# Comparisons of the record sort: eight per-slot operations with a scalar per partition in bf16 instead of one, and the node one-hot in four pieces

## The edit

The two comparisons of a group, each one operation on 8 slots with two tensors read (one with int32 and float32 inputs, 128x832, one with bf16 and int32 inputs, 128x1024), become 16 operations on one slot each, which compare a bf16 row with a float32 scalar per partition. A cast to float32 of the bucket numbers, one for four groups, is added to give those scalars. The node one-hot, one operation of 128x1024, becomes four of 128x256, and the waits on it count four times as far. The outputs and their types are the same.

```diff
--- before.py
+++ after.py
@@ -857,7 +857,7 @@
     s_ids, s_early, s_row = c.sems("r_ids_in", 2), c.sem("r_first_locals_in"), c.sems("r_rows_in", 2)
     s_bond, s_sc = c.sems("r_bonds_in", DEEP // QUAD), c.sems("r_scattered", DEEP // QUAD)
     s_hot, s_equal, s_read, s_pos = c.sem("r_hot"), c.sem("r_equal"), c.sem("r_positions_read"), c.sem("r_positions")
-    s_x, s_xv = c.sem("r_x_done"), c.sem("r_x_copied")
+    s_x, s_xv, s_bucket = c.sem("r_x_done"), c.sem("r_x_copied"), c.sem("r_own_buckets")
     QUADS, LONG, BOTH = DEEP // QUAD, LOOK * HALF // QUAD, BK + P
     TURNS_R = SLOTS // (LOOK * HALF)
     X_0, XV_0 = 2 * GRPS, 2 * QUADS
@@ -877,7 +877,9 @@
     junk = [beyond[:, top + n * BOTH:top + (n + 1) * BOTH] for n in range(2)] + [c.small[:, 80:80 + BOTH]]
     assert top + 2 * BOTH <= (NB + 1) * (XW - D)
     equal = c.blk_s[:, Q_COLS:Q_COLS + HALF * BOTH].rearrange("p (k b) -> p k b", k=HALF)
-    assert Q_COLS + HALF * BOTH <= S_COLS
+    top = Q_COLS + HALF * BOTH
+    bucket_f = c.blk_s[:, top:top + 2 * GRPS * HALF].bitcast(F32)
+    assert top % 2 == 0 and top + 2 * GRPS * HALF <= S_COLS
     posf = c.small[:, 0:DEEP].rearrange("p (q j) -> p q j", j=QUAD)
     pos = c.small[:, DEEP:2 * DEEP].bitcast(I32)
     index = c.small[:, 2 * DEEP:2 * DEEP + 1]
@@ -918,7 +920,7 @@
             sp.dma_start(c.blk_s[:, 0:Q_COLS], c.q_tables[2].to_broadcast([P, Q_COLS])).then_inc(s_tab, 16)
             sp.wait_ge(s_first, 4)
             for n in range(2):
-                sp.wait_ge(s_hot, n + 1)
+                sp.wait_ge(s_hot, 4 * n + 4)
                 load_rows(n, n)
             for k in range(2):
                 sp.wait_ge(c.s_copy[k], 16)
@@ -928,7 +930,7 @@
                 with sp.Fori(part * (TURNS_R // SPARTS), (part + 1) * (TURNS_R // SPARTS)) as i:
                     for g in range(LOOK):
                         u = i * LOOK + g
-                        sp.wait_ge(s_hot, u + 3)
+                        sp.wait_ge(s_hot, u * 4 + 12)
                         load_rows(u + 2, g % 2)
                         sp.wait_ge(s_sc[2 * (g % GRPS)], i * (2 * QUAD * 16) + g // GRPS * (QUAD * 16))
                         load_bonds(u, 2 * (g % GRPS))
@@ -952,19 +954,26 @@
             dve.wait_ge(s_first, 4)
 
             def mark(n, to):
-                nc.vector.tensor_scalar(hot_t[to], locals_[n], index, None, ALU.is_equal).then_inc(s_hot, 1)
+                for k in range(0, HALF, 2):
+                    nc.vector.tensor_scalar(hot_t[to][:, k:k + 2, :], locals_[n][:, k:k + 2, :], index, None,
+                                            ALU.is_equal).then_inc(s_hot, 1)
 
             def locate(i, g):
                 u, n, t = i * LOOK + g, g % 2, g // GRPS
-                bucket = ids[t][:, g % GRPS, 0, :].bitcast(I32)
                 dve.wait_ge(s_ids[t], 16 * i + 16)
-                nc.vector.tensor_tensor(equal[:, :, 0:BK], bucket.unsqueeze(2).to_broadcast([P, HALF, BK]),
-                                        c.iota[:, 0:BK].unsqueeze(1).to_broadcast([P, HALF, BK]),
-                                        ALU.is_equal).then_inc(s_equal, 1)
+                if g % GRPS == 0:
+                    nc.vector.tensor_copy(bucket_f.rearrange("p (g k) -> p g k", k=HALF),
+                                          ids[t][:, :, 0, :].bitcast(I32)).then_inc(s_bucket, 1)
+                    dve.wait_ge(s_bucket, i * 2 + (t + 1))
+                own = [bucket_f[:, g % GRPS * HALF + k:g % GRPS * HALF + k + 1] for k in range(HALF)]
+                for k in range(HALF):
+                    nc.vector.tensor_scalar(equal[:, k, 0:BK], c.iota_b[:, 0:BK], own[k], None,
+                                            ALU.is_equal).then_inc(s_equal, 1)
                 dve.wait_ge(s_row[n], (16 * GRPS) * i + 16 * (g // 2 + 1))
-                nc.vector.tensor_tensor(equal[:, :, BK:BOTH], buckets[n],
-                                        bucket.unsqueeze(2).to_broadcast([P, HALF, P]), ALU.is_equal).then_inc(s_equal, 1)
-                dve.wait_ge(s_equal, u * 2 + 2)
+                for k in range(HALF):
+                    nc.vector.tensor_scalar(equal[:, k, BK:BOTH], buckets[n][:, k, :], own[k], None,
+                                            ALU.is_equal).then_inc(s_equal, 1)
+                dve.wait_ge(s_equal, u * (2 * HALF) + 2 * HALF)
                 for h in range(2):
                     q = (2 * g + h) % QUADS
                     done = i * (LOOK * HALF) + QUAD * (2 * g + h)
@@ -1005,7 +1014,7 @@
 
             with pe.Fori(0, TURNS_R) as i:
                 for g in range(LOOK):
-                    pe.wait_ge(s_hot, i * LOOK + (g + 1))
+                    pe.wait_ge(s_hot, i * (4 * LOOK) + (4 * g + 4))
                     for h in range(2):
                         find(i, g, h)
```

## What the kernel has to compute

```python
# layer 0: mean of neighbours both ways, then a GRU cell
a_in  = seg_mean((h @ W_in.T + b_in)[src], dst)
a_out = seg_mean((h @ W_out.T + b_out)[dst], src)      # sums over edges by src
x = layernorm(x + gru(concat(a_in, a_out), h))
# layer 1: messages from x[src], x[dst] and the 64 values of the edge, summed by src
m = relu(concat(x[src], x[dst], edge_attr) @ W1 + b1) @ W2 + b2
m = m * sigmoid(edge_attr @ Wa + ba)
x = layernorm(x + x + segment_sum(m, src))
```

## Where the time went without the edit

| what | value |
|---|---|
| time, median of 3 | 14005.82 us (14005.5 to 14013.05) |
| the profiled execution's own time | 14025.38 us |
| its span | 14023.4 us |
| first and last start of a scatter of `sort_records` (L1061) | 2397.0 and 6863.8 us |
| stretch 2379 to 4600 us: GpSimd (POOL) busy | 1703.11 of 2221 us |
| the same stretch: VectorE (DVE) busy | 1203.32 us |
| the same stretch: TensorE matmul (PE) busy | 781.22 us |
| the same stretch: busy share of the DMA engines | 0.64 |
| comparison with 0 to 103 (DVE L961) | x416, 1016 ns each |
| comparison with the slot's buckets (DVE L965) | x416, 1216 ns each |
| node one-hot (DVE L955) | x418, 757 ns each |
| multiply and sum into a position (DVE L974) | x3328, about 395 ns each |

### One profiled run, no edit

One profiled execution on the slowest core, in us unless ns is written; L12 is line 12 of the kernel. 1 busy time (PEld: TensorE's weight loads), 2 busy tenths in 40 slices (PEclk: granted clock), 3 DMA queues, 4 the chain that ended last, 5 costly groups with the idle time before them and its releaser, 6 DMA issues. The chain is left out here.

```text
span 14023.4 us, 243621 instructions
## 1 busy us (share of the span) xinstructions
PE 8570.3 (61%) x53687; PEld 7649.0 (55%) x53688; DVE 7855.3 (56%) x22211; ACT 2750.6 (20%) x7304; POOL 9894.3 (71%) x10125
## 2 busy tenths in 40 slices
PE   3777775333333333333477777697777777777775
PEld 3555554333333333333377777556777777777775
DVE  6555555555555555555577777664444455444444
ACT  0000000111111111111000000053444444444444
POOL 3777775777777777777777777405777777777774
PEclk9555555555555555556688888898999999999998
DMA  5822223666666666666677777603333334333336
GB/s 182 298 54 54 54 54 85 191 190 188 189 189 190 187 190 191 188 189 190 173 184 188 184 188 185 126 27 88 79 79 79 79 86 95 80 79 80 79 80 82
DMA packets 2665576, 1884.05 MB, mean 134 GB/s; under 512 B 1375879, under 2 KB 2460455, under 8 KB 2664868
## 3 DMA queue, kind: packets, MB, share of 16 engines
q1 hardware_dynamic: 2003018, 923.76, 26.2%
q0 software_dynamic: 377360, 782.89, 19.8%
q10 hardware_dynamic: 284998, 175.59, 4.2%
HBM read 1509.53 MB, written 483.44 MB: 142 GB/s over the span
## 5 line engine op out<-in xcount | busy, mean ns | idle before, releaser
L1807 POOL DMA_INDIRECT p<-q_rows,small x3432 | 3255.8, 949 | 1659.1 <-issue 967.2
L1002 PE MATMUL bank<-p,ring 128*128 x6656 | 1548.3, 426 | 2928.3 <-DVE ring L955 2925.8
L1002 PEld LDWEIGHTS bank<-p,ring 128*128 128x128 f32 x6656 | 1437.0, 328 | 3039.5 <-issue 3039.4
L1061 POOL DMA_INDIRECT edges_a<-ring,small x1664 | 1727.8, 1038 | 592.5 <-issue 451.4
L1061 POOL DMA_INDIRECT edges_b<-ring,small x1664 | 1725.8, 1037 | 507.3 <-issue 453.4
L804 POOL DMA_INDIRECT ring<-in_x,ring x1664 | 1572.5, 945 | 533.4 <-issue 512.1
L1845 PE MATMUL bank<-ring 128*128 128x256 f32 x3432 | 1225.4, 443 | 955.1 <-DVE p L1757 954.1
L1203 POOL DMA_INDIRECT ring<-in_x,small x1352 | 1278.0, 945 | 466.8 <-issue 405.9
L836 PE MATMUL bank<-ring 128*128 128x129 f32 x3328 | 1237.7, 489 | 589.6 <-DMA ring<-in_x,ring 457.4
L1757 DVE TENSOR_TENSOR p<-bank,p 128x512 f32<-128x512 f32 x858 | 552.9, 686 | 1780.8 <-DMA p<-q_rows,small 1779.5
L1223 PE MATMUL bank<-p,ring 128*128 128x129 f32 x8360 | 1202.2, 313 | 505.7 <-DVE ring L1151 505.6
(11 more groups left out here) (284 smaller groups left out, 13662.5 us busy)
## 6 DMA issues: line engine op xcount, KB each, us to landing
p<-rows_by_slot SPq DMA_DIRECT2D x418, 928.0 KB
p<-edges_b SPq DMA_DIRECT2D x530, 262.0 KB
p<-edges_a SPq DMA_DIRECT2D x520, 262.0 KB
bonds_by_dst<-in_bond ACTq DMA_DIRECT2D x5, 20625.0 KB, 159.2
ring<-edges_b SPq DMA_DIRECT2D x1920, 33.0 KB
ring<-edges_a SPq DMA_DIRECT2D x1792, 33.0 KB
p<-q_rows,small POOLq DMA_INDIRECT x3432
ring<-bonds_by_dst ACTq DMA_DIRECT2D x1672, 32.0 KB
```

The lines of the kernel that those rows point to most:

```text
L1002: last = nc.tensor.matmul(found[q][:, j, :], hot_t[g % GRPS][:, QUAD * h + j, :], x, start=True, stop=True, skip_group_check=True)
L1061: pool.indirect_dma_start(out=c.edges[s], out_offset=bass.IndirectOffsetOnAxis(ap=pos[:, k:k + 1], axis=0), in_=rec[:, k, :], in_offset=No ...
L1807: pool.indirect_dma_start(out=gath[g][:, k, :], out_offset=None, in_=c.q_dram, in_offset=bass.IndirectOffsetOnAxis(ap=gidx[g][:, k:k + 1], ...
```

## Measured

New time over old: 0.9868, so faster.

The changed kernel takes 13823.79 us, median of 3 (13823.36 to 13824.06), against 14005.82 us: 182 us less, a ratio of 0.9868 with a 95% interval of 0.9846 to 0.9891.

The account below looks back on a forecast made before the run. The prediction took GpSimd's chain of scatters to bound the sort, with VectorE only delaying them. Regaining 0.4 us times 416 groups, about 165 us, takes 14006 to 13840 us, range 13770 to 13970.

Parts of the forecast that it names:

- The pace: In the sort, GpSimd's chain of 3328 scatters sets the time, 0.963 + 0.30 us each; VectorE's own work is off the path.
- The ceiling: In the sort, scatters' mean exceeds their median by 75 ns, 0.6 us per group: about 250 us, all VectorE can cost.
- Which operations: In the sort, long scatters meet VectorE's long operations, such as the 0.75 us one-hot or 1.22 us comparison, ending 0.83 us after.
- Why the change helps: In the sort, three long VectorE operations (3.0 us per group) become twenty; scatters wait for one short piece, regaining 0.4 us per group.
- The remainder: In the sort, 0.2 of the 0.6 us per group stays, partly from the untouched multiply-and-sum operations.
- The other side: In the sort, scatters wait for the whole run of twenty operations, losing 1.5 us per group, near 14380 us; slower: chance 0.11.

## Review

### Why the prediction was right

The forecast was 13840 us, 165 us faster, with a range of 13770 to 13970 us; 13823.79 us was measured, 182 us faster. The main cause is that GpSimd's 3328 indirect scatters, which set the pace of the sort, are far less held up by VectorE: the time they take over 0.960 us each fell from 259 to 73 us, and the stage from 4467 to 4281 us. Most of that comes from the comparisons, which held scatters up for 169 us while they read two tensors from SBUF, and for 2.5 us now that they read one. One step of the reasoning behind it, why the new comparisons help, was wrong.

- **The pace.** It said that the stage is a chain of scatters of 0.96 us with 0.30 us between them, and that VectorE's own work is off the path. Right. In the traces of all fourteen kernels the sort took 4208 us plus the time that scatters were held up, to within 0.4 us. With 1.21 us more VectorE work per group in the changed kernel, a sum over one tensor, the time was 13897 us, 133 us under the kernel before and 73 us over the changed one, where 1.21 us times 416 groups would have been 504 us more; 46 of the 73 us are scatters held up longer, nearly all at the multiply-and-sums, and the rest lies outside the sort. With the comparisons' results in PSUM every comparison takes longer, and the kernel is the fastest of all, 13775 us.
- **The ceiling.** It put all that VectorE can cost at about 250 us. It measured 259 us, and the kernel with the results in PSUM, where all but 10 us of it is gone, sorts 249 us faster than before by the traces and is 255 us faster in all.
- **Which operations.** It named the two long comparisons and the one-hot. Right: 169 of the 259 us lie in scatters that end a fixed 0.84 us behind the end of a comparison, 47 us behind the one-hot.
- **Why the change helps.** It said that three long operations become twenty short ones, so a scatter waits for the rest of one short piece. This step failed for the comparisons, which carry most of the gain. The old comparison of two tensors cut by slot into sixteen pieces took 14185 us, 163 us more than before: a scatter that began 0.5 to 0.6 us into a run of eight such pieces waited for its end in 92 of 98 cases, and some that began just ahead of the run waited up to 1.8 us. What helps is that the new comparison reads one tensor, with a scalar per partition: of the 917 scatters that began within the sixteen new ones none lost over 0.05 us. A long sum over one tensor delayed none of the 399 scatters that began within it; a two-tensor operation of the same length delayed all 288 that began between 0.1 and 1.0 us into it. For the one-hot, which reads one tensor and still holds scatters up when whole, the step holds: with the comparisons changed and the one-hot whole the kernel took 13891 us, and 61 us were held up by the one-hot, against 5 us in pieces.
- **What it did not see.** It took each of the three long operations as a saving of its own. But what stands ahead of a long two-tensor operation decides where in it a scatter begins, and so how long it waits. The one-hot in pieces alone made the kernel 140 us slower (14162.7 us): it takes 0.44 us longer, so the first comparison, still long, starts just as a scatter does and holds it up for 0.87 us in 260 of 416 groups, where it had been 0.37 us in 299. A sum of 0.45 us put in its place, with the one-hot whole, has the same effect, 404 us held up against 259. The forecast was spared this since the comparisons changed too.
- **The remainder.** It let 0.2 us per group stay. 73 us over 416 groups are 0.18 us, nearly all of it (65 us) at the multiply-and-sums, which read two tensors. That part isn't a constant: it was 37 us before and 65 to 113 us in the kernels built on the changed one that keep both inputs in SBUF. So the size of this term came out right in part by luck.
- **The other side.** The way in which it could have become slower, a scatter that waits for a whole run of short operations, is real, but it is the two-tensor pieces that do it. The sixteen new comparisons held up 2.5 us in all.

### What to carry to other kernels

Where GpSimd issues indirect DMAs back to back and sets the pace, look at the spread of their durations, not at VectorE's busy share: here the time over the undelayed 0.96 us was what VectorE cost, and the operation whose end lay a fixed time ahead of a late end was the one that cost it. Have VectorE read one tensor from SBUF in such a stage (a scalar per partition, or the second operand from PSUM), and cut a one-tensor operation into pieces where it still holds scatters up, as the one-hot did; cutting a two-tensor one didn't help here. As long as a long two-tensor operation is left, anything ahead of it moves the place where scatters meet it, so judge a part of such a change by a run of the whole, and not by adding up parts.

### What the runs showed of the hardware

- A scatter that begins from 0.1 us on in a long VectorE operation that reads two tensors from SBUF ends 0.83 to 0.84 us behind the end of that operation, the same for the two kinds there are: 1.01 us on int32 and float32, 1.22 us on bf16 and int32. Between two long ones a scatter nearly always got in (in the kernel before, all 360 that began in the first comparison). Between short ones of 128x128 on two tensors, 0.2 us apart, it often did not (92 of 98 that began 0.5 to 0.6 us into the run waited for its end), while in those of 128x104 the 311 that began ahead of the last 0.3 us lost at most 0.13 us. The difference isn't explained.
- The one-hot reads one tensor, yet whole it holds scatters up, and in another way. In the kernel before, the 35 that began 0.1 to 0.2 us into its 0.75 us lost 0.49 us in the mean. It also caught scatters already under way: the 66 that began 0.2 to 0.4 us ahead of it all ended 0.12 us behind its end, 0.21 us late in the mean. The added two-tensor operation did not: of the 209 scatters that began up to 0.7 us ahead of it none lost over 0.01 us. The Trainium skill's page "SBUF — State Buffer", section "Who interferes with whom", puts `tensor_scalar` among the operations that can take both port pairs when their operands allow it; the trace agrees for the one-hot. The bf16 comparisons are of the same kind and hold up 2.5 us in all; that they are over before it matters is argued, not shown.
- A multiply-and-sum of 0.39 us with its second operand in PSUM holds up nothing; with both in SBUF it held up 65 us over the kernel.
- VectorE's work of a group is released by the landing of a scatter, so the two engines run locked to each other: 0.45 us of harmless work moved the sort by 145 us, and 0.9 us moved it back.
